# All value matmuls of the own-token steps placed with the queries

### What does this kernel compute?

```python
x = x + layernorm(attention(layernorm(x)))
x = x + layernorm(ffn(layernorm(x)))

# attention
q, k, v = proj(wq), proj(wk), proj(wv)            # each x @ w.T, by head
q = (q @ fq1_w.T + fq1_b) * (q @ fq2_w.T + fq2_b)
k = (k @ fk1_w.T + fk1_b) * (k @ fk2_w.T + fk2_b)
kv = cumsum over chunks of einsum('bhncd,bhnce->bhnde', kc, vc)   # chunks of 64, state before
inter = einsum('bhncd,bhnde->bhnce', qc, kv)
intra = masked(einsum('bhncd,bhnmd->bhncm', qc, kc)) @ vc
o = o * rsqrt(mean(o * o) + EPS) * norm_w
return o @ wo.T
```

### Which lines change?

In steps 1 to 60 the plan of pieces had, in both halves of a step, two value pieces for every key or query piece. Now the keys' half has its four key pieces alone, and the queries' half has four value pieces ahead of each query piece. TensorE follows this order; its wait for the eviction of the values' bank (`vf_lo`) stands ahead of the queries instead of the keys. ScalarE's eviction of the keys waits for the end of the keys' half, which is now the last key piece.

```diff
--- before.py
+++ after.py
@@ -126,13 +126,10 @@
         has_v = 1 <= f <= 60
         for half, name in enumerate(("k", "q")):
             for j in range(4):
-                if half == 0 or not has_v:
-                    plan.append((name, h * 4 + j, False))
-                if has_v:
-                    for i in range(2):
-                        plan.append(("v", (g % 4) * 16 + half * 8 + j * 2 + i, False))
                 if half == 1 and has_v:
-                    plan.append((name, h * 4 + j, False))
+                    for i in range(4):
+                        plan.append(("v", (g % 4) * 16 + j * 4 + i, False))
+                plan.append((name, h * 4 + j, False))
             ends[name, 64 + f] = len(plan)
         if has_v:
             ends["vf", f] = len(plan)
@@ -845,29 +842,23 @@
 
 
                 tensor.wait_ge(ks_lo, 64 + f)
+                for j in range(4):
+                    projection(PK, take("k", h * 4 + j), j, lh, ll)
+                    if j == 1:
+                        window(t, 2 * h)
+                middle(f)
+
+                if f <= 1:
+                    tensor.wait_ge(vp_lo, 68)
+                tensor.wait_ge(qs_lo, f)
                 if has_v:
-                    if f == 1:
-                        tensor.wait_ge(vp_lo, 68)
-                    else:
-                        tensor.wait_ge(vf_lo, f - 1)
+                    tensor.wait_ge(vf_lo, f - 1)
                     if vg % 4 == 0 and vtb == 0:
                         tensor.wait_ge(ln_lo, n_ln)
                 for j in range(4):
-                    projection(PK, take("k", h * 4 + j), j, lh, ll)
                     if has_v:
-                        values(2 * j)
-                        values(2 * j + 1)
-                    if j == 1:
-                        window(t, 2 * h)
-                middle(f)
-
-                if f == 0:
-                    tensor.wait_ge(vp_lo, 68)
-                tensor.wait_ge(qs_lo, f)
-                for j in range(4):
-                    if has_v:
-                        values(8 + 2 * j)
-                        values(9 + 2 * j)
+                        for i in range(4):
+                            values(4 * j + i)
                     projection(PQ, take("q", h * 4 + j), j, lh, ll)
                     if j == 1:
                         window(t, 2 * h + 1)
@@ -1136,7 +1127,7 @@
                 token_roots(t, 2 * h)
                 if f < 16:
                     jobs_at(64 + f, 0)
-                scalar.wait_ge(rg_use, ENDS["k", 64 + f] - (2 if 1 <= f <= 60 else 0))
+                scalar.wait_ge(rg_use, ENDS["k", 64 + f])
                 scalar.copy(k_h[:], PK[:]).then_inc(ks_hi, 1)
                 if f < 16:
                     jobs_end(64 + f, 0)
```

### What did one profiled run look like?

The page is one execution under the profiler, slowest core; times in us unless marked ns, Lnnn a source line. Parts: engine busy times, 40 slices in busy tenths (PEclk is TensorE's granted clock), DMA queues, the critical chain, the costliest instruction groups (busy, mean ns, idle before and its releaser), DMA issues.

```text
span 5404.4 us, 79976 instructions; the slowest of 8 cores (5385.8 to 5404.4 us)
## 1 busy us (share of the span) xinstructions
PE 5297.6 (98%) x28224; PEld 2627.6 (49%) x28224; DVE 2100.9 (39%) x3491; ACT 1222.9 (23%) x1833; POOL 268.3 (5%) x477
## 2 busy tenths in 40 slices
PE   7999999999999999999999999999999999999998
PEld 3554554545544554445445554444555445544443
DVE  4655655655554564205034220503433043230051
ACT  2333333323333343102012110201221012120010
POOL 1221001001000000000000000000000000000000
PEclk8999999999999999999999999999999999999999
DMA  7988777777777777537365553635555355533356
GB/s 231 288 261 242 234 226 239 235 230 248 231 220 231 239 243 227 162 102 206 102 199 187 178 170 102 197 111 183 198 177 168 111 191 168 170 101 113 102 180 188
DMA packets 434835, 1025.32 MB, mean 190 GB/s; under 512 B 47858, under 2 KB 48114, under 8 KB 406804
## 3 DMA queue, kind: packets, MB, share of 16 engines
q1 hardware_dynamic: 369988, 679.64, 41.5%
q0 software_dynamic: 63456, 339.84, 20.1%
q10 hardware_dynamic: 1008, 0.73, 0.1%
HBM read 906.77 MB, written 113.25 MB: 189 GB/s over the span
## 4 chain that ended last, share of the span: by engine, by line
PE 92%; DVE 3%; DMA 2%; ACT 1%; issue 1%; DVEq 0%; ACTq 0%; POOL 0%; POOLq 0%; SPq 0%
PE pk L583 9%; PE pk L584 9%; PE pk L585 9%; PE pq L583 6%; PE pq L584 6%; PE pq L585 6%; PE pv L583 6%; PE pv L585 6%; PE pv L584 6%; PE pf L583 3%; PE pf L585 3%; PE pf L584 3%; PE po L583 3%; PE po L584 3%; PE po L585 3%; PE ps L583 2%
## 5 line engine op out<-in xcount | busy, mean ns | idle before, releaser
L583 PE MATMUL pk<-ln_h,ring 128*128 128x512 bf16 x2048 | 777.3, 380 | 7.3 <-DVE vb L1205 7.3
L584 PE MATMUL pk<-ln_l,ring 128*128 128x512 bf16 x2048 | 777.7, 380 | 0.0
L585 PE MATMUL pk<-ln_h,ring 128*128 128x512 bf16 x2048 | 777.6, 380 | 0.0
L583 PE MATMUL pv<-ring,ln_h 128*128 128x512 bf16 x1408 | 534.1, 379 | 8.3 <-DVE fmw_l L1359 6.1
L584 PE MATMUL pv<-ring,ln_h 128*128 128x512 bf16 x1408 | 534.1, 379 | 0.0
L585 PE MATMUL pv<-ring,ln_l 128*128 128x512 bf16 x1408 | 534.1, 379 | 0.0
L583 PE MATMUL pq<-ln_h,ring 128*128 128x512 bf16 x1024 | 388.1, 379 | 8.2 <-DMA ring<-sc_wq 8.2
L585 PE MATMUL pq<-ln_h,ring 128*128 128x512 bf16 x1024 | 388.1, 379 | 0.0
L584 PE MATMUL pq<-ln_l,ring 128*128 128x512 bf16 x1024 | 388.1, 379 | 0.0
L585 PEld LDWEIGHTS pk<-ln_h,ring 128*128 128x128 bf16 x2048 | 200.7, 98 | 242.4 <-issue 1.3
L583 PEld LDWEIGHTS pk<-ln_h,ring 128*128 128x128 bf16 x2048 | 200.6, 98 | 235.5 <-issue 9.3
(11 more groups left out here) (346 smaller groups left out, 9259.7 us busy)
## 6 DMA issues: line engine op xcount, KB each, us to landing
ring<-sc_wv SPq DMA_DIRECT2D x1168, 256.0 KB, 3.5
ring<-sc_wk SPq DMA_DIRECT2D x448, 256.0 KB, 3.6
ring<-sc_wf SPq DMA_DIRECT2D x320, 256.0 KB, 2.6
ring<-sc_wq SPq DMA_DIRECT2D x256, 256.0 KB, 3.0
ring<-sc_wo SPq DMA_DIRECT2D x256, 256.0 KB, 2.6
abuf<-pw POOLq DMA_DIRECT2D x45, 1024.0 KB, 11.0
abuf<-nw POOLq DMA_DIRECT2D x45, 1024.0 KB, 12.1
xs<-xo POOLq DMA_DIRECT2D x25, 1024.0 KB, 8.6
```

The source lines that it names most:

```text
L583: tensor.matmul(out, lT_hi, r_hi, start=start, stop=False)
L584: tensor.matmul(out, lT_hi, r_lo, start=False, stop=False)
L585: return tensor.matmul(out, lT_lo, r_hi, start=False, stop=stop)
```

### How long did it take before?

| | |
|---|---|
| Two timed runs | 5410.0 and 5777.49 us (median 5593.74) |
| Profiled execution, its time | 5405.98 us |
| Span of its slowest core (core 5) | 5404.4 us |
| Spans of the eight cores | 5385.8 to 5404.4 us |
| Mean granted clock of TensorE | 0.992 to 0.993 |
| TensorE matmul busy | 5297.6 us (98%) |
| VectorE, ScalarE busy | 2100.9 us (39%), 1222.9 us (23%) |
| The ring's DMA queue (q1) | 679.64 MB, 41.5% of 16 engines' span |
| GpSimd's DMA queue (q0) | 339.84 MB, 20.1% |

### What was expected?

The prediction took TensorE to bound the steps of own tokens, so the change could act only through waits. Its terms summed as 5406 + 15 + 5 - 4 = 5422 us; it predicted 5420 us, range 5398 to 5462.

### Faster or slower?

Change in run time: +1.0%.

| | before | after |
|---|---|---|
| Device time | 5402.74 to 5411.62 us | 5448.1 to 5478.32 us |
| Ratio, 95% interval | | 1.0104, 1.009 to 1.0119 |
| Profiled span, slowest core | 5404.4 us (core 5) | 5452.3 us (core 1) |
| TensorE waits on ring pieces, 1600 to 2300 us, by core | 0.0 to 4.7 us | 23.8 to 33.1 us |
| The same, 2300 us to the end, by core | 1.9 to 8.3 us | 14.1 to 26.3 us |

The kernel became 1.04% slower, about 56 us. Averaged over the eight cores, the profiled span rose from 5397.3 to 5439.5 us, by 42; the cores also lie further apart (5422.2 to 5452.3 us, before 5385.8 to 5404.4), and the time is that of the slowest.

What follows compares the result with a forecast made beforehand.

Steps and rivals of the forecast that it cites:

- The demand and its collision: Ring in own steps: keys ask for 100 GB/s, queries 250, before about 200 throughout; 250 fits when nothing else runs.
- 0 to 2 us more waiting in each of these steps, 15 in all: First 16 own steps, where weight jobs still load: added TensorE waits on ring pieces, estimated at 15 us in all.
- 5 us in the steps after output stages: Own steps after output stages: 5 us of added waiting estimated.
- The values' eviction: Start of three steps: the 7.3 us wait goes, a good part returns at the next transposition window; 4 us net gain.
- The other side, 5400 us because eight slots hide all landings: Ring: light key halves refill the eight slots, all landings stay hidden, only the values' wait goes; 5400 us.

### Why was the prediction wrong?

I forecast 5420 us, with 5398 to 5462 as the range and a loss of 16 us in the sum. The kernel lost 56 us (ratio 1.0104, 1.009 to 1.0119) and took 5448.1 to 5478.32 us. The direction and the place of the loss were right; the size was not.

**Main cause.** The weights come in pieces of 256 KB through a ring of eight slots. All 16 value pieces of a step now fall into its queries' half, which then asks for an estimated 250 GB/s (five pieces in 5.2 us). Other transfers run in the same half, the DMA engines fill up (share 0.99 to 1.04, 318 to 348 GB/s), pieces land after 10.3 us, and the eight slots, which hold 6 to 8 us of work, run dry. TensorE's waits on ring pieces rose from 7.3 to 55.9 us on the core that ended last. The reserve shows it: with ten slots in the ring and the new order as it was, the kernel took 5393.09 and 5395.13 us in two executions and waited 1.8 to 12.7 us for pieces, against 5392.58 to 5398.16 us for the old order with ten slots. (Both gave up three quarters of a bias row and three copies of a mask for the room, so their results are wrong, but they do as many matmuls.)

**The demand and its collision: right.** The forecast said that 250 GB/s fits alone and not beside the 1 MB loads of second-layer weights in the first 16 steps. Cutting those loads to 64 KB in the changed kernel brought the waits of the first 700 us of own steps from 33.1 us to 5.1 us on one core, and the time to 5434.83 us, beside 5404.91 us for the kernel before on that chip.

**"0 to 2 us more waiting in each of these steps, 15 in all": the step that failed.** On the core that ended last it was 31.1 us (33.1 less 2.0), about twice as much. I took the median landing of query pieces in the kernel before, 5.8 us, and compared it with a cover of 6.5 us, the work in the eight slots ahead of a query piece. But the median of a mix of quiet and full stretches says nothing of the full ones, and the change moved more traffic into exactly these. There a piece needed 10.3 us. Nor did I weigh the value pieces, four in a row at 0.64 us each: 24.4 of the 33.1 us were waits for them. The unused bandwidth of the keys' half (DMA share 0.21 to 0.40) could not help, as a ring holds no more than its slots.

**"5 us in the steps after output stages": too small too.** Outside the first 16 steps it was 17.5 us (22.8 less 5.3). Changing only the steps from 17 on gave 5430.31 us, some 25 us over the kernel before. The trace shows the same collision with other transfers: at each of the six places where this core waited over 1 us between 2300 and 4500 us, a 1 MB load of a token block and a 1 MB store ran beside the queries' half. Before the one at 2850 us, value pieces landed after 6.8 us and query pieces after 7.7, at a DMA share of 0.80. With ten slots these later waits fell from 14.1 to 26.3 us by core to 0.0 to 5.3. No run took the token transfers alone away.

**The clock: left out.** The sum had waits alone. After most of the longer waits TensorE worked at the lower clock level for a time (matmuls 0.43 us apart instead of 0.215). Its busy time on this core rose by 10.8 us, from 5298.7 to 5309.5, for the same 28224 matmuls; that is what is left of the 52.1 us when waits gained and lost are counted.

**The values' eviction: right, slightly undersold.** I said that the wait for VectorE to empty the values' bank goes. Its 7.3 us at the start of three steps went. I let 3 us of it come back at the transpositions of the next window; their waits rose by 0.6 us (18.1 to 18.7). With ten slots in both kernels, where pieces are hardly waited for, the new order's cores took 5382.1 us in the mean and the old order's 5391.1.

With the measured sizes the sum is 31.1 + 17.5 - 7.3 + 11 = 52 us on this core, the growth of its span.

**The other side, 5400 us because eight slots hide all landings:** it needed ten, with which the kernel took 5393.09 and 5395.13 us.

### What carries over to other kernels?

When a change moves demand from one half of a period into the other, the mean rate of the period says little. Compare the bytes that the dense half wants, with all other transfers that run in it, to what the DMA engines deliver in a full stretch, and the difference to the slots of the buffer. Use landing times from full stretches, not a median over all. If TensorE is the bound, add something for its clock: of the seven ring waits of over 2 us between 1600 and 2300 us on core 1, six were followed by some microseconds at half speed, in all steps 11 us for 49 us of added waits.

### What did the runs show of the hardware?

- Two slots of 256 KB decided over 50 us: the changed kernel took 5448.1 to 5478.32 us with eight and 5393.09 or 5395.13 us with ten. In the old order the same two slots were worth about 12 us (5404.71 to 5409.84 against 5392.58 to 5398.16).
- The full stretch from 1855 to 1870 us delivered 318 to 348 GB/s, for the ring's queue and GpSimd's together, and value pieces slowed from a median of 3.5 us (the whole kernel before) to 10.3 us beside two 1 MB loads. The Trainium skill, "DMA: Bandwidth & Descriptors", section "Issuing engines are not separate DMA queues", says that transfers of all issuing engines interleave on the same 16 DMA engines, and the trace agrees with that: the ring's pieces, issued by SyncE, landed late while GpSimd's loads ran.
- A TensorE wait of 2.3 us, up to 1743.3 us, was enough to see matmuls 0.43 us apart after it instead of 0.215, for seven in a row; then the full clock came back. A wait of 3.4 us, up to 2011.7 us, was followed by none. The length of one wait alone did not decide.
